# First cross-attention without opening products of zeros, two experts' weights loaded ahead, and the last experts' gates spread by products with the identity

## The diff under test

Three things change. In the first attention the product of zeros goes, and the first product of a unit opens the bank (`start=True` on group 0 of tile 0). The weights of experts 0 and 1 of the first experts get buffers of their own, which live through the kernel, and are loaded in the first attention behind the small vectors. In the last experts the turn, the copy and the 0/1 table go: the gates of expert e, one column of `router.p`, are given as a stationary operand that repeats it 128 times, and the identity is the moving one, in two halves of 112 tokens.

```diff
--- before.py
+++ after.py
@@ -213,6 +213,8 @@
         self.wg, self.bg, self.b1 = r.sb("wg", [D, 8]), r.sb("bg", [1, 8]), r.sb("b1", [128, 32])
         self.gamma, self.beta, self.wr = r.sb("gamma", [D, 1]), r.sb("beta", [D, 1]), r.sb("wr", [D, 8])
         self.loaded = r.sem("vectors_loaded")
+        self.w1, self.w2 = r.sb("w1", [D, 2, 4 * 128]), r.sb("w2", [128, 2, 4, D])
+        self.w1_in, self.w2_in = r.sem("w1_in"), r.sem("w2_in")
 
     def load(self, sp, d):
         for t, key in ((self.wg, "L0_ffn_Wg"), (self.bg, "L0_ffn_bg"), (self.b1, "L0_ffn_b1"),
@@ -220,6 +222,11 @@
             sp.dma_start(t[:, :], d[key]).then_inc(self.loaded, 16)
         sp.wait_ge(self.loaded, 16 * 6)
 
+    def load_experts(self, sp, d):
+
+        sp.dma_start(self.w1[:, :, :], d["L0_ffn_W1"][:, 0:2, :]).then_inc(self.w1_in, 16)
+        sp.dma_start(self.w2[:, :, :, :], d["L0_ffn_W2"][:, 0:2, :, :]).then_inc(self.w2_in, 16)
+
 
 def gelu_experts(nc, name, norm, n, x, ident, d, small, laid):
 
@@ -233,15 +240,17 @@
     EP = E // PARTS
     with Region(nc, name) as r:
         laid.work(r, d)
+
         xn = r.sb("xn", [D, NTOK])
         wg, bg, b1 = small.wg, small.bg, small.b1
-        w1 = r.sb("w1", [D, E, J * 128])
-        w2, b2 = r.sb("w2", [128, E, J, D]), r.sb("b2", [E, D])
+        w1 = r.sb("w1", [D, E - EP, J * 128])
+        w2, b2 = r.sb("w2", [128, E - EP, J, D]), r.sb("b2", [E, D])
         gate_t = r.sb("gate_t", [E, NTOK])
         hs = r.sb("hs", [128, 2, J, NTOK])
         acc = r.sb("acc", [TT, NT, D])
         b2_in = r.sem("b2_in")
-        w1_in, w2_in = ([r.sem(f"{w}_in{i}") for i in range(PARTS)] for w in ("w1", "w2"))
+        w1_in, w2_in = ([own] + [r.sem(f"{w}_in{i}") for i in range(1, PARTS)]
+                        for w, own in (("w1", small.w1_in), ("w2", small.w2_in)))
         router = Router(nc, r, bg, True)
         h_ps = [r.ps(f"h{i}", [128, 512]) for i in range(J)]
         y_ps = [r.ps(f"y{i}", [128, 512]) for i in range(4)]
@@ -250,6 +259,13 @@
         h_ready, h_act, y_ready, gated, gates_copied, out_ready, added = (
             r.sem(s) for s in ("h_ready", "h_act", "y_ready", "gated", "gates_copied", "out_ready", "added"))
 
+        def w1_of(e, j):
+            at = slice(128 * j, 128 * j + 128)
+            return small.w1[:, e, at] if e < EP else w1[:, e - EP, at]
+
+        def w2_of(e, j):
+            return small.w2[:, e, j, :] if e < EP else w2[:, e - EP, j, :]
+
         def y_of(e, t):
             first = (e % 2) * NT * D + t * D
             return y_ps[BANK[e]][0:TT, first:first + D]
@@ -258,10 +274,10 @@
 
             @block.sync
             def _(sp):
-                for k in range(PARTS):
-                    e = slice(EP * k, EP * k + EP)
-                    sp.dma_start(w1[:, e, :], d["L0_ffn_W1"][:, e, :]).then_inc(w1_in[k], 16)
-                    sp.dma_start(w2[:, e, :, :], d["L0_ffn_W2"][:, e, :, :]).then_inc(w2_in[k], 16)
+                for k in range(1, PARTS):
+                    e, to = slice(EP * k, EP * k + EP), slice(EP * k - EP, EP * k)
+                    sp.dma_start(w1[:, to, :], d["L0_ffn_W1"][:, e, :]).then_inc(w1_in[k], 16)
+                    sp.dma_start(w2[:, to, :, :], d["L0_ffn_W2"][:, e, :, :]).then_inc(w2_in[k], 16)
                 sp.dma_start(b2[:, :], d["L0_ffn_b2"]).then_inc(b2_in, 16)
                 laid.first(sp)
 
@@ -288,7 +304,7 @@
 
                         if e:
                             pe.wait_ge(h_act, (e - 1) * J + j + 1)
-                        nc.tensor.matmul(h_ps[j][:, 0:NTOK], w1[:, e, 128 * j:128 * j + 128], xn[:, :],
+                        nc.tensor.matmul(h_ps[j][:, 0:NTOK], w1_of(e, j), xn[:, :],
                                          start=True, stop=True).then_inc(h_ready, 1)
 
                 def down(e):
@@ -300,7 +316,7 @@
                     pe.wait_ge(h_act, (e + 1) * J)
                     for t in range(NT):
                         for j in range(J):
-                            mm = nc.tensor.matmul(y_of(e, t), hs[:, e % 2, j, TT * t:TT * t + TT], w2[:, e, j, :],
+                            mm = nc.tensor.matmul(y_of(e, t), hs[:, e % 2, j, TT * t:TT * t + TT], w2_of(e, j),
                                                   start=(j == 0), stop=(j == J - 1))
                     mm.then_inc(y_ready, 1)
 
@@ -397,8 +413,6 @@
         gamma, beta, wr = small.gamma, small.beta, small.wr
         gu = r.sb("gu", [D, E, 2 * J * 128])
         dw = r.sb("dw", [128, E, J, D])
-        gate_t = r.sb("gate_t", [E, NTOK])
-        pick = r.sb("pick", [E, E, 128])
         xe = [r.sb(f"xe{i}", [D, NTOK]) for i in range(2)]
         hs = [r.sb(f"hs{i}", [128, NTOK]) for i in range(2 * J)]
         gu_in, dw_in = ([r.sem(f"{w}_in{i}") for i in range(PARTS)] for w in ("gu", "dw"))
@@ -407,10 +421,10 @@
         g_ps, u_ps = ([r.ps(f"{k}{i}", [128, 512]) for i in range(J)] for k in ("g", "u"))
         y_ps = r.ps("y", [128, 512])
 
-        mean_ps, var_ps, logit_ps, turned_ps = g_ps[0], g_ps[1], u_ps[0], u_ps[1]
-        (picked, gates_copied, normed, gate_ready, xe_ready, g_ready, u_ready, silu_done, h_ready, h_used, added) = (
-            r.sem(s) for s in ("picked", "gates_copied", "normed", "gate_ready", "xe_ready", "g_ready", "u_ready",
-                               "silu_done", "h_ready", "h_used", "added"))
+        mean_ps, var_ps, logit_ps = g_ps[0], g_ps[1], u_ps[0]
+        (normed, gate_ready, xe_ready, g_ready, u_ready, silu_done, h_ready, h_used, added) = (
+            r.sem(s) for s in ("normed", "gate_ready", "xe_ready", "g_ready", "u_ready", "silu_done", "h_ready",
+                               "h_used", "added"))
         with nc.Block() as block:
 
             @block.sync
@@ -424,26 +438,22 @@
             def _(pool):
                 router.gpsimd(pool)
 
-                nc.gpsimd.memset(pick[:, :, :], 1.0).then_inc(picked, 1)
-                pool.wait_ge(picked, 1)
-                nc.gpsimd.affine_select(out=pick[:, :, :], in_=pick[:, :, :], compare_op=ALU.is_equal, fill=0.0,
-                                        base=0, pattern=[[-1, E], [0, 128]], channel_multiplier=1)\
-                    .then_inc(picked, 1)
-
             @block.tensor
             def _(pe):
                 norm.tensor(pe, n, x, mean_ps, var_ps, y_ps)
                 pe.wait_ge(normed, 1)
                 router.tensor(pe, xn, wr, logit_ps)
                 norm.keep_clock(y_ps, 17)
-                router.turn(pe, ident, turned_ps)
 
                 def spread(e):
 
                     if e >= 2:
                         pe.wait_ge(xe_ready, e - 1)
-                    nc.tensor.matmul(gate_ps[e % 2][:, 0:NTOK], pick[:, e, :], gate_t[:, :],
-                                     start=True, stop=True).then_inc(gate_ready, 1)
+                    for t in range(NT):
+                        mm = nc.tensor.matmul(gate_ps[e % 2][:, TT * t:TT * t + TT],
+                                              router.p[:, t, e:e + 1].broadcast_to([TT, 128]), ident[0:TT, 0:TT],
+                                              start=True, stop=True)
+                    mm.then_inc(gate_ready, 1)
 
                 def up(e):
                     if e % EP == 0:
@@ -467,8 +477,7 @@
                                          start=(e == 0 and j == 0), stop=(e == E - 1 and j == J - 1))\
                             .then_inc(h_used, 1)
 
-                pe.wait_ge(picked, 2)
-                pe.wait_ge(gates_copied, 1)
+                pe.wait_ge(router.gates, 1)
                 spread(0)
                 spread(1)
                 for e in range(E):
@@ -484,8 +493,6 @@
                 norm.scalar(act, n, var_ps)
                 router.scalar(act)
                 nc.scalar.preload_act_table_set("silu_and_others")
-                act.wait_ge(router.turned, 1)
-                nc.scalar.activation(gate_t[:, :], turned_ps[0:E, 0:NTOK], ACT.Copy).then_inc(gates_copied, 1)
                 for e in range(E):
                     for j in range(J):
                         act.wait_ge(g_ready, e * J + j + 1)
@@ -1363,7 +1370,6 @@
         rows, spots = r.sb("rows", [HP, NG]), r.sb("spots", [HP, NG, HP])
         shift = [r.sb(f"shift{i}", [KP, HQ]) for i in range(2)]
         inv, outs = r.sb("inv", [HP, NG]), r.sb("outs", [HP, NG, D])
-        zero = r.sb("zero", [1, 1], BF16)
         s_ps = [r.ps(f"s{i}", [128, 512]) for i in range(NS)]
         o_ps = [r.ps(f"o{i}", [128, 512]) for i in range(2)]
         t_ps, shift_ps, back_ps = (r.ps(n, [128, 512]) for n in ("t", "shift", "back"))
@@ -1393,6 +1399,7 @@
                 sp.wait_ge(masked, 2 * KT)
                 sp.dma_start(mask[:, 0, :, :], d["mask0"][3, :, :, :]).then_inc(mask_in[3], 16)
                 small.load(sp, d)
+                small.load_experts(sp, d)
 
             @block.tensor
             def _(pe):
@@ -1428,19 +1435,18 @@
                     n, t = divmod(m, KT)
                     if t == 0:
```

(8 more changed lines are left out.)

## The program it belongs to

```
x = x + mamba(_layernorm(x))
x = x + _L0_xattn_ref(_layernorm(x), ctx_1024, mask, W_Q, W_K, W_V, W_fc)     # changed: 8 heads, 1500 keys, 56 queries
    scores = einsum('bhqd,bhkd->bhqk', Q, K) * SCALE;  scores = where(mask, -1e9, scores)
    attn = softmax(scores);  ctx = einsum('bhqk,bhkd->bhqd', attn, V);  return ctx @ W_fc
x = x + _L0_ffn_ref(_layernorm(x), Wg, bg, W1, b1, W2, b2)                    # changed: 8 experts, all computed
    gate_probs = softmax(x @ Wg + bg);  selected = the two largest, normalised to sum 1
    h = gelu(einsum('bsf,efh->bseh', x, W1) + b1)
    return einsum('bsef,bse->bsf', einsum('bseh,ehf->bsef', h, W2) + b2, selected)
x = x + gru(_layernorm(x));  x = x + xattn_32_heads(_layernorm(x), ctx_1024)
x = x + experts(layernorm(x) * gamma + beta)                                  # changed: 8 experts, all computed
    dense_gate = the two largest of softmax(xf @ router_w.T), zero elsewhere
    for eid in range(8):
        xe = xf * dense_gate[:, eid:eid + 1]
        gate, up = split(xe @ gate_up_w[eid].T);  out += (silu(gate) * up) @ down_w[eid].T
```

## Where the time went without the edit

| what | value |
|---|---|
| times, median of 3 | 466.63 us (465.56, 466.63, 484.41) |
| profiled execution | 465.38 us; span of its slowest core 463.7 us, of the others from 460.9 us |
| granted TensorE clock, mean of each core | 0.981 to 0.995 |
| busy in the whole span | PE 93%, DVE 69%, ACT 52%, POOL 36% |
| first attention, 100 to 115 us | PE 15.00 of 15.00 us, DVE 14.14, ACT 6.49, POOL 12.50 |
| products of zeros (line 1438) | 8, from 86.8 to 164.5 us |
| first experts | DMAs issued from 177.41 us; last product of the router starts at 181.88 us, first product on the weights at 182.17 us |
| in them, PE idle before line 291 | 3.7 us in 4 waits, all for ScalarE (line 340), from 184.9 us on |
| last experts | chain on TensorE from 424.9 to 458.55 us, then one DVE addition of 0.39 us |

### Its profile

The page is one execution under the profiler, slowest core; times in us unless marked ns, Lnnn a source line. Parts: engine busy times, 40 slices in busy tenths (PEclk is TensorE's granted clock), DMA queues, the critical chain, the costliest instruction groups (busy, mean ns, idle before and its releaser), DMA issues. The chain is left out here.

```text
span 463.7 us, 10891 instructions; the slowest of 8 cores (460.9 to 463.7 us)
## 1 busy us (share of the span) xinstructions
PE 429.5 (93%) x3936; PEld 313.9 (68%) x3936; DVE 319.4 (69%) x679; ACT 242.6 (52%) x576; POOL 166.5 (36%) x335
## 2 busy tenths in 40 slices
PE   9799889999999988997689999999999999997995
PEld 8476778899999877986673345555555555446785
DVE  4599945999999945864428888888888886302532
ACT  4688533443333345662528238866766766772221
POOL 4344400587777536895030012221212211312000
PEclk9999999999999999999989999999999999998999
DMA  8900032333200005994211030535437303002700
GB/s 163 314 33 2 1 124 80 115 111 96 71 2 1 1 0 143 287 180 107 61 25 39 22 83 4 126 62 118 93 71 144 69 19 85 2 4 49 224 0 11
DMA packets 23411, 36.42 MB, mean 79 GB/s; under 512 B 7251, under 2 KB 14602, under 8 KB 23358
## 3 DMA queue, kind: packets, MB, share of 16 engines
q1 hardware_dynamic: 22958, 34.77, 30.0%
q0 software_dynamic: 400, 0.96, 1.1%
HBM read 20.56 MB, written 0.11 MB: 45 GB/s over the span
## 5 line engine op out<-in xcount | busy, mean ns | idle before, releaser
L2132 ACT ACTIVATE cross_p<-cross_s_ps 125x448 f32<-125x448 f32 x192 | 93.9, 541 | 46.3 <-PE cross_s_ps L1920 45.3
L2242 DVE TENSOR_TENSOR cross_top<-cross_a_ps,cross_top 125x448 f32<-125x448 f32 x158 | 92.5, 620 | 16.8 <-PE cross_a_ps L1872 16.6
L1910 PE MATMUL cross_s_ps<-cross_s_y,keys_k_y 64*128 64x224 bf16 x384 | 79.0, 259 | 0.0
L1920 PE MATMUL cross_s_ps<-cross_s_x,keys_k_x 64*128 64x224 bf16 x384 | 75.3, 256 | 0.0
L1514 POOL TENSOR_TENSOR cross_ring<-cross_ring,cross_shift 125x224 f32<-125x224 f32 x87 | 63.8, 769 | 30.5 <-ACT cross_shift L1483 16.7
L1928 PE MATMUL cross_s_ps<-cross_s_f,keys_k_x 64*128 64x448 bf16 x192 | 67.2, 351 | 0.0
L1872 PE MATMUL cross_a_ps<-cross_s_y,keys_k_y 64*128 64x224 bf16 x348 | 65.6, 259 | 0.0
L1442 PE MATMUL cross_o_ps<-cross_ctx_n,cross_ring 125*112 125x129 f32 x384 | 57.1, 276 | 0.7 <-ACT cross_ring L1499 0.7
L2023 PE MATMUL cross_o_ps<-cross_p,cross_v 125*20 125x224 f32 x768 | 55.2, 360 | 0.5 <-ACT cross_p L2132 0.5
L1442 PEld LDWEIGHTS cross_o_ps<-cross_ctx_n,cross_ring 125*112 125x112 f32 x384 | 52.2, 176 | 3.7 <-ACT cross_ring L1499 1.4
L1404 PE MATMUL cross_s_ps<-cross_q,context_ctx_t 128*125 128x224 f32 x192 | 51.3, 354 | 1.1 <-PEq L31 1.1
(11 more groups left out here) (349 smaller groups left out, 766.8 us busy)
## 6 DMA issues: line engine op xcount, KB each, us to landing
keys_k_x<-all_k_all SPq DMA_DIRECT2D x64, 93.8 KB, 3.1
experts_w<-in_L_ffn_W SPq DMA_DIRECT2D x8, 512.0 KB, 4.3
context_ctx_t<-in_ctx_t SPq DMA_DIRECT2D x4, 750.0 KB, 9.8
cross_ctx_n<-in_ctx_n SPq DMA_DIRECT2D x4, 750.0 KB
keys_k_y<-all_hidden SPq DMA_DIRECT2D x16, 187.5 KB, 5.0
keys_k_y<-all_k_all SPq DMA_DIRECT2D x16, 187.5 KB, 5.5
cross_mask<-in_mask SPq DMA_DIRECT2D x4, 656.2 KB
experts_gu<-in_L_ffn_gate_up_w SPq DMA_DIRECT2D x4, 512.0 KB
```

Of the source, the lines that this page charges most:

```text
L1910: return nc.tensor.matmul(by_query(s_ps[:, GU * (m % 2) + k, :], t), k_y[n % NY][rows_t, k, KP * tile:KP * tile + 128], s_y[n // 2][rows_t ...
L1920: return nc.tensor.matmul(bank[:, :, first:first + HT * SH], k_x[n % NX][rows_t, k, KP * tile:KP * tile + 128], s_x[n // 2][rows_t, GU * ( ...
L2132: nc.scalar.activation(p[m % NP][:, k, :], s_ps[0:KP, GU * (m % 2) + k, 0:GQ], ACT.Exp)\
L2242: nc.vector.tensor_tensor(top[n % 2][:, t, :], bank, top[n % 2][:, t, :], ALU.max)\
```

## Timing with the edit

The kernel now needs 1.5% less time.

| what | before | after |
|---|---|---|
| median of the runs at full clock | 466.1 us (465.56 and 466.63) | 459.3 us (458.0 to 460.3) |
| ratio | | 0.9853, 95% interval 0.9812 to 0.9893 |
| profiled execution, slowest core's span | 465.38, 463.7 us | 459.26, 457.6 us |

The ratio is 6.9 us of 466.1 us (466.1 x 0.0147), with an interval of 5.0 to 8.8 us.

A forecast was written before the change was run, and what follows sets the result against it. TensorE was taken to bound both places where work is saved. Terms of 2.7, 2.8 and 0.2 us sum to 5.7 us off 466 us, less a little for another core or wait: 461.0 us, range 458.5 to 465.0 us.

The forecast's parts named there:

- The 0.7 us taken off for others: Whole kernel: from the 5.7 us sum off 466 us, a little less that another core or wait takes, giving 461 us.
- Last experts, predicted 2.8 us off: Last experts: earlier first spread 0.73 us, six loop spreads 2.0 us, first two a few tenths; 2.8 us in all.
- A spread in the loop: Last experts' loop: each spread falls from 0.76 to about 0.43 us, six of them by 2.0 us.
- Leaving out the turn and the copy: Last experts' start: the new spread can start where the turn did, 433.62 instead of 434.35 us, saving 0.73 us.
- The first two spreads: Last experts, besides the six spreads in the loop: the first two fall by a few tenths of a us.
- The fear that loading one column 128 times over would run at half pace: Slower case: half-pace loads grow the loop about 3 us, early DMAs delay queues, first attention gives 1 us; 468 us.
- First attention, predicted 2.7 us: First attention: dropping the product of zeros saves 3.4 us at most over eight units, counted as 2.7 us.
- The ceiling: First attention: zero-product step 1.25 us against 0.82 us plain, so eight units give 0.43 x 8 = 3.4 us at most.
- the discount: First attention: 3.4 cut to 2.7 us, as the last unit runs partly behind ScalarE and VectorE, 94% busy, may limit.
- First experts, predicted 0.2 us: First experts: early loads of the weights save only 0.2 us, since the first product does not wait for DMAs.
- The reading of the trace: First experts: first product on the weights starts 0.29 us behind the router's last, no DMA wait; later waits are for ScalarE.

## Looking back

### Why the prediction was right in direction and which steps missed

**Main cause.** The time fell by 1.5% because TensorE, which paces both places, lost two kinds of low products from its path. With the zero products alone taken out, the first attention went from 112.25 to 108.8 us; with the new spread of the gates alone, the last experts' stretch from the end of their idle products to the last addition (turn, copy, spreads and the loop) went from 25.35 to 22.63 us on every core. That is 3.45 + 2.72 = 6.2 us of the measured 6.9 us (5.0 to 8.8). The recurrent stage between them, which nobody changed, took 1.2 us less and the second attention 0.65 us less; 1.1 us were given back at the start of the last experts.

**The forecast as a whole.** It was 5.0 us: 2.7 for the first attention, 2.8 for the last experts and 0.2 for the first experts, less 0.7 us for other cores and waits. Two steps failed. The first attention was put 0.75 us too low, and the recurrent stage was put at nothing, without a reason, where it gave 1.2 us. The 0.7 us taken off for others stood near the 1.1 us given back, but no wait or core had been named for it: that is luck.

**Last experts, predicted 2.8 us off: right but for one small term.** Measured 2.72 us. A spread in the loop was said to go from 0.76 us, its cost on both sides, to 0.43 us; the chain of waits shows 0.43 us, and the products behind it fell from 0.95 to 0.77 us, together 0.32 us for each of six spreads. Leaving out the turn and the copy gave 0.73 us, as forecast. The first two spreads were to give a few tenths more and gave 0.06 us (1.18 to 1.12 us from the first spread to the loop). The forecast came from products of the same shape elsewhere in the trace (112 rows by 112 columns). The fear that loading one column 128 times over would run at half pace did not come true: such a load took 192 ns (median), and that of a full 128 by 128 operand 190 ns.

**First attention, predicted 2.7 us: direction right, size too small.** The ceiling was computed correctly, 8 x 0.43 = 3.4 us, and then cut because VectorE was 94% busy and the last unit ran behind ScalarE. Nothing was to be cut: 3.45 us came back. VectorE's idle time before its masking of the scores was mostly a wait for TensorE (9.4 of 10.5 us), and with a faster TensorE it fell to 8.1 us. The failed step is the discount: an engine that is nearly full but that waits only for the pacing engine still has that room.

**First experts, predicted 0.2 us: in effect nothing.** They took 37.70 us before and 37.65 us after. With only the early loads the kernel took 466.33 us (465.95 to 466.62), and taking them out of the changed kernel left its median core (over the cores with a mean clock above 0.97) at 455.1 us against 455.4 us. The reading of the trace was right: the first product on these weights stood 0.29 us behind the router's last one and waited for no DMA, and the later waits of TensorE there (2.7 us in three on core 7, not the 3.7 us in four noted before the change) were for ScalarE.

**What the sum left out: the recurrent stage.** It went from 18.1 to 16.9 us though no line of it changed. Its TensorE waits for two weights, issued at the stage's start, and the second, of 128 KB, lands last. It landed after 6.5 us (median of the cores) before and 5.25 us after. In all profiled kernels, it landed in 4.9 to 5.3 us in the three without products of zeros, and in 6.5 to 7.1 us in the seven with them, wherever these stood and whether they had 1 row or 125. With eight products of zeros put into the changed kernel at the end of the first attention, where they open nothing, the weight took 7.05 us and the stage 18.8 us. So the eight more instructions of each kind in TensorE's stream ahead of the stage did this, and not the opening of the banks. The DMA view shows the likely way: a single packet of 16 KB in an instruction queue starts 4.6 us behind the weight's issue in the changed kernel, 1.1 us behind it with the eight products and 1.3 us in the kernel before, inside the transfer. That queue is read as TensorE's, an inference: the kernel before has 32 such packets for 7,872 records of TensorE, 246 to a packet, and in every kernel TensorE made 242 to 248 (medians) between two packets. The Trainium skill, page "Runtime: NRT & Kernel Launch", section "Instruction fetch mechanics", says that an engine's code is refilled in 16 KiB blocks of 256 instructions and that the cost of crossing a block is mostly hidden; the trace agrees with the block (16 KB packets, near 256 records apart), and if the packet is what held the weight up, its cost was not hidden here. That the packet holds up the weight's packets, rather than another effect of the count, is argued and not shown: adding eight products to the kernel before left the packet inside the transfer, so the other direction stays untested. Single cores also speak against the packet alone: on core 2 of the changed kernel the weight took 7.1 us though the packet started 6.0 us behind its issue, and in the kernel before with rows of zeros added to its low products it took 4.7 us on core 1 with the packet at 2.0 us.

**What was given back.** The stretch from the start of the last experts to the end of their idle products (TensorE's products whose results nobody reads, which keep it busy) took 8.44 us on five of eight cores before and 9.3 to 9.6 us on seven of eight after. The longer cores are those whose granted clock was at half (1.2 GHz) for 3.4 us there, three before and seven after; on core 1 the mean was 1.00 before and 0.82 after. In both kernels TensorE stands idle for 2.45 us just ahead of the stage. With only the early loads this stretch took 8.45 to 11.0 us, so it varies without the new spread. Why the clock fell on more cores after is open.

**Why low products cost so much.** Keeping every product and column and adding rows of zeros (from 1 to 125 rows for the opening product, from 8 to 128 for the table and the gates) cut the first attention to 109.4 us and the gates' stretch to 23.01 us, 5.2 of the 6.2 us, and took the median core from 462.4 to 456.5 us, 5.9 us of the change's 7.1. With 125 rows the weights of the zeros were loaded while the score was still running (load at 97.76 us, product at 97.95 us); with 1 row the load began only with the product itself, at 98.27 us, 0.28 us of idle ahead of it. The Trainium skill, page "TensorE: Matmul & The Clock Gate", section "Step-by-step: what each phase is for", says that a load is pulled ahead of running products when the row groups don't conflict or when it goes to the background weight buffer. The trace agrees that loads at full height are pulled ahead; it does not show which of the two conditions the 1-row load missed.

### What to carry to other kernels

A product of 1 or 8 rows between products of 112 to 128 rows costs TensorE 0.36 to 0.38 us here on top of its columns (2.86 us over eight opening products; 0.19 us on each side of a spread): pad its rows with zeros, or drop it. When the pacing engine gets faster, discount the gain only for waits that will appear on others, not for their busy share. And after any edit look at the stages behind it too: eight products more or fewer changed the landing of a weight in a later stage, probably through a 16 KB code load that fell into its transfer, and this was worth 1.2 to 1.9 us here.

### What was not expected of the hardware

- The height alone: the same bf16 product of 258 columns made a step of 1.25 us with 1 row and of 0.94 us with 125 rows; plain steps take 0.82 us.
- A 128 KB load that took 5.25 us took 7.05 us with eight more products in TensorE's stream, issued 46 us earlier.
- Eight products of 1 row behind one another (1.09 us), two transposes and 0.70 us of idle were followed by 3.4 us at half clock (1.2 GHz) on four of eight cores; the 16 final products there then took 4.95 us on core 7, where the changed kernel takes 3.27 us. With the same eight products in the kernel before it was three of eight cores; in the kernels before and after no core has the clock at half there. What in those products brings it about was not tested.
